# GpSimd's weight pieces held back, and tokens rounded straight from PSUM, ahead of a dense mixture of experts

**Profiler page.** How to read it: one execution, slowest core, us unless ns; L and a number is a source line. 1 busy time by engine, 2 the same in 40 slices (tenths; PEclk the granted TensorE clock), 3 DMA queues, 4 the chain that set the end, 5 groups by cost and what they waited for, 6 DMA issues and landing times.

```text
span 215.7 us, 3897 instructions; the slowest of 8 cores (213.2 to 215.7 us)
## 1 busy us (share of the span) xinstructions
PE 197.4 (91%) x1380; PEld 164.9 (76%) x1380; DVE 164.5 (76%) x336; ACT 131.4 (61%) x253; POOL 81.9 (38%) x100
## 2 busy tenths in 40 slices
PE   5769999999999998999879999888998999999994
PEld 1659976789988895667757779687798989868884
DVE  0265988787784898885987956948679998999882
ACT  2125785675470689664568765644287799958750
POOL 0030723444240111660527674664204508944100
PEclk9999999999999999999999999969999999999999
DMA  5997560000033000000251330312200000000001
GB/s 92 233 237 179 177 176 6 5 0 5 0 97 100 0 0 3 0 2 0 55 131 49 97 100 0 99 41 71 86 5 0 3 0 0 0 3 2 0 0 49
DMA packets 15289, 11.33 MB, mean 53 GB/s; under 512 B 3541, under 2 KB 13327, under 8 KB 15271
## 3 DMA queue, kind: packets, MB, share of 16 engines
q1 hardware_dynamic: 15271, 11.10, 19.6%
HBM read 10.83 MB, written 0.26 MB: 51 GB/s over the span
## 4 chain that ended last, share of the span: by engine, by line
PE 63%; DVE 18%; ACT 6%; issue 5%; DMA 4%; POOL 1%; SPq 1%; ACTq 0%; DVEq 0%
PE banks L75 12%; PE banks L77 11%; PE banks L76 11%; PE banks L550 6%; PE banks L520 5%; PE banks L502 5%; DMA x<-in_x 4%; PE banks L443 3%; DVE x_mx L1441 2%; DVE f_hl L1749 2%; DVE x_prob L1448 2%; DVE x_rs L1454 1%; DVE kp_l L1500 1%; PE banks L613 1%; DVE bn L1413 1%
## 5 line engine op out<-in xcount | busy, mean ns | idle before, releaser
L1885 POOL TENSOR_TENSOR x_prob<-x_prob,x_ri 128x308 f32<-128x308 f32 x32 | 22.0, 707 | 34.2 <-DVE x_ri L1456 34.2
L1749 DVE TENSOR_TENSOR f_hl<-f_h,f_hh 128x512 fp32r<-128x512 f32 x32 | 31.2, 985 | 2.4 <-ACT f_hh L1314 1.8
L1307 ACT ACTIVATE f_h<-banks,f_cols 128x256 f32<-128x256 f32 (+1 forms) x48 | 24.4, 544 | 10.1 <-PE banks L77 9.8
L1878 POOL TENSOR_TENSOR f_w_l<-raw,f_w_h 128x512 fp32r<-128x512 f32 x16 | 21.1, 1321 | 11.9 <-ACT f_w_h L1081 11.9
L75 PE MATMUL banks<-f_hh,f_w_h 128*128 128x256 f32 (+1 forms) x58 | 20.4, 352 | 1.5 <-DVE f_hl L1749 0.8
L1115 ACT COPY x_pT<-banks 77x512 f32<-77x512 f32 x32 | 17.1, 583 | 7.2 <-PE banks L502 7.1
L75 PE MATMUL banks<-xh,f_w_h 128*128 128x256 f32 (+1 forms) x58 | 20.2, 348 | 0.8 <-ACT f_h L1182 0.4
L76 PE MATMUL banks<-f_hl,f_w_h 128*128 128x256 f32 (+1 forms) x58 | 19.3, 333 | 0.0
L76 PE MATMUL banks<-xl,f_w_h 128*128 128x256 f32 (+1 forms) x58 | 19.3, 333 | 0.0
L77 PE MATMUL banks<-f_hh,f_w_l 128*128 128x256 f32 (+1 forms) x58 | 19.2, 331 | 0.0
L502 PE MATMUL banks<-ident,x_prob 128*77 128x128 f32 x128 | 18.5, 286 | 0.7 <-POOL x_prob L1885 0.4
(11 more groups left out here) (241 smaller groups left out, 507.0 us busy)
## 6 DMA issues: line engine op xcount, KB each, us to landing
raw<-in_L_ffn_W SPq DMA_DIRECT2D x8, 512.0 KB, 4.0
wo<-in_L_xattn_Wo SPq DMA_DIRECT2D x2, 512.0 KB, 7.8
raw<-in_L_xattn_Wk SPq DMA_DIRECT2D x2, 384.0 KB, 6.2
raw<-in_L_xattn_Wv SPq DMA_DIRECT2D x2, 384.0 KB, 7.1
raw<-in_L_xattn_Wq SPq DMA_DIRECT2D x2, 256.0 KB, 7.9
f_h<-in_L_ffn_up_w SPq DMA_DIRECT2D x1, 512.0 KB, 7.9
f_h<-in_L_ffn_down_w SPq DMA_DIRECT2D x1, 512.0 KB, 5.2
raw<-in_L_xattn_Wq SPq DMA_DIRECT2D x1, 512.0 KB, 6.5
```

The source lines that it names most:

```text
L1307: last = S_.activation(h1[:, s % RING1, hs], bank(s % 2, P, hs.stop - hs.start, hs.start), ACT.Relu, bias=cols[:, c:c + 1])
L1749: V.tensor_tensor(hl1[:, b], h1[:, b], hh1[:, b].bitcast(F32), ALU.subtract).then_inc(M["h_lo"], 1)
L1878: G.tensor_tensor(lo[0:rows, ws], raw[0:rows, s, piece * BANK:(piece + 1) * BANK], hi[0:rows, ws].bitcast(F32), ALU.subtract).then_inc(RAW ...
L1885: G.tensor_tensor(prob[:, j % 3, hs], prob[:, j % 3, hs], ri[:, j % 2, hs].unsqueeze(2).broadcast_to([P, HALF, NK]), ALU.mult).then_inc(X[ ...
```

**Timings so far.**

| | before |
|---|---|
| median of 3 runs | 216.9 us (216.41 to 217.47) |
| the profiled execution, its own time | 217.56 us |
| its span, slowest core | 215.7 us (cores: 213.2 to 215.7) |
| TensorE matmul busy | 197.4 us, 91% |
| VectorE busy | 164.5 us, 76% |
| ScalarE busy | 131.4 us, 61% |
| GpSimd busy | 81.9 us, 38% |
| mean granted TensorE clock, core by core | 0.976 to 1.000 |

**Computes.**

```python
x = x + xattn0(layernorm(x), ctx)         # 16 heads of 64, 77 keys
x = x + moe0(layernorm(x))                # routed experts, relu squared
x = x + xattn1(layernorm(x), ctx)         # as xattn0: softmax(q k^T / 8) v, then Wo
# the last block, on t = layernorm(x); x here is [4, 128, 128] for each core
q, k, v = t @ Wq + bq, t @ Wk + bk, t @ Wv + bv
t = t + (softmax(q @ k^T / sqrt(128)) @ v) @ Wo + bo
gates = softmax(t @ Wg + bg)                              # 8 experts, all of them used
h = relu(einsum('bsh,ehd->bsed', t, W1) + b1)             # 512 wide
y = einsum('bse,bseh->bsh', gates, einsum('bsed,edh->bseh', h, W2) + b2)
x = x + (t + y)
```

**Change tried.** GpSimd's piece 6 waits until the first pair is normalised, and piece 9 until the first pair's softmax is done. The tokens' high part is written by ScalarE from PSUM, the low part by VectorE from PSUM, and the float32 copy in SBUF follows on ScalarE; the same goes for the hidden tokens. ScalarE, in place of VectorE, copies the attended heads of item 7. VectorE's gate rows come after the first hidden tokens, and the split of the experts' second bias comes later by itself.

```diff
 def attended_on_act(L, j):
-    return L == 1 and j < ITEMS - 2
+    return L == 1 and j != ITEMS - 2
 def second_half(b):
...
                     pe.wait_ge(M["gT_hi"], 1)
                     pe.wait_ge(M["gT_lo"], 1)
                     pe.wait_ge(M["x2T_sb"], NPAIR)
+                    pe.wait_ge(M["x2T_lo"], NPAIR)
                 elif u == LEAD // 2:
                     pe.wait_ge(M["acc_set"], 1)
                 else:
...
                     need(act, X[L]["pv_psum"], j - 1)
                     S_.copy(pT[:, j % 2, HALF * odd:HALF * (odd + 1)].rearrange("k m t -> k (m t)"), bank(4 + odd, NK, BANK)).then_inc(X[L]["t_sb"], 1)
+            def attended(L, j):
+                _, half, bp, _ = of_item(j)
+                act.wait_ge(X[L]["pv_psum"], j + 1)
+                S_.copy(oT[:, half * HALF:(half + 1) * HALF, bp], by_batch(bank(6, P, BANK), HALF)).then_inc(X[L]["oT_sb"], 1)
+
             def slot(L, k, before_exp, after_exp):
                 if 2 <= k < ITEMS + 2 and (L, k) != (0, 2):
                     weights_T(L, k - 2)
                 before_exp(k)
                 if 2 <= k < ITEMS + 2 and attended_on_act(L, k - 2):
-                    act.wait_ge(X[L]["pv_psum"], k - 1)
-                    half, bp = of_item(k - 2)[1:3]
-                    S_.copy(oT[:, half * HALF:(half + 1) * HALF, bp], by_batch(bank(6, P, BANK), HALF)).then_inc(X[L]["oT_sb"], 1)
+                    attended(L, k - 2)
                 if (L, k) == (0, 1):
                     for n in range(2):
                         values(0, n, values_bank(0, n))
...
                 if k == 8:
                     f1_tokens(0)
                     w_hi(7)
+                    f1_tokens_sb(0)
                     f1_queries(0)
             def f1_tokens(pr):
                 b, ts = BANK1["tokens"][pr], slice(pr * PW, (pr + 1) * PW)
                 act.wait_ge(M["xnT_psum"], pr + 1)
+                S_.copy(xh[:, ts], bank(b, P, PW)).then_inc(M["xT_hi"], 1)
+
+            def f1_tokens_sb(pr):
+                b, ts = BANK1["tokens"][pr], slice(pr * PW, (pr + 1) * PW)
+                act.wait_ge(M["xT_lo"], pr + 1)
                 S_.copy(xT[:, ts], bank(b, P, PW)).then_inc(M["xT_sb"], 1)
             def f1_queries(pr):
...
             def f1_hidden(pr):
                 b, ts = BANK1["x2T"][pr], slice(pr * PW, (pr + 1) * PW)
                 act.wait_ge(M["x2T_psum"], pr + 1)
+                S_.copy(xh[:, ts], bank(b, P, PW)).then_inc(M["x2T_hi"], 1)
+
+            def f1_hidden_sb(pr):
+                b, ts = BANK1["x2T"][pr], slice(pr * PW, (pr + 1) * PW)
+                act.wait_ge(M["x2T_lo"], pr + 1)
                 S_.copy(xT[:, ts], bank(b, P, PW)).then_inc(M["x2T_sb"], 1)
             def f1_gate_exps(pr):
...
                 weights_T(1, ITEMS - 1)
                 w_hi(8)
                 f1_exps(0)
+                attended(1, ITEMS - 1)
                 w_hi(9)
                 f1_weights_T(0)
                 f1_hidden(0)
+                f1_hidden_sb(0)
             def f1():
                 f1_relu(0)
                 f1_tokens(1)
                 f1_hi(0)
+                f1_tokens_sb(1)
                 f1_relu(1)
                 f1_gate_exps(0)
                 f1_relu(2)
...
                 f1_weights_T(1)
                 w_hi(11)
                 f1_relu(6)
+                f1_hidden(1)
                 f1_hi(6)
-                f1_hidden(1)
+                f1_hidden_sb(1)
                 f1_relu(7)
                 f1_gate(0)
                 f1_gate_exps(1)
...
                 dve.wait_ge(X[1]["sim"], ITEMS)
                 V.tensor_scalar(gT[:], sel_raw[:, 0:TOK], 0.0, None, ALU.mult).then_inc(M["small_hi"], 1)
                 V.tensor_copy(sel[:], sel_raw[:]).then_inc(M["small_hi"], 1)
+
+            def f1_bias2_rows():
                 dve.wait_ge(M["small_hi"], 5)
                 V.tensor_copy(b2_h[0:E1], b21[:]).then_inc(M["small_hi"], 1)
                 V.tensor_copy(b2_h[LOW:], b21[:]).then_inc(M["small_hi"], 1)
...
             def f1_tokens_lo(pr):
                 ts = slice(pr * PW, (pr + 1) * PW)
-                dve.wait_ge(M["xT_sb"], pr + 1)
-                V.tensor_copy(xh[:, ts], xT[:, ts]).then_inc(M["xT_hi"], 1)
                 dve.wait_ge(M["xT_hi"], pr + 1)
-                V.tensor_tensor(xl[:, ts], xT[:, ts], xh[:, ts].bitcast(F32), ALU.subtract).then_inc(M["xT_lo"], 1)
+                V.tensor_tensor(xl[:, ts], bank(BANK1["tokens"][pr], P, PW), xh[:, ts].bitcast(F32), ALU.subtract).then_inc(M["xT_lo"], 1)
             def f1_values(pr):
                 dve.wait_ge(M["v_psum"], pr + 1)
...
             def f1_hidden_lo(pr):
                 ts = slice(pr * PW, (pr + 1) * PW)
-                dve.wait_ge(M["x2T_sb"], pr + 1)
-                V.tensor_copy(xh[:, ts], xT[:, ts]).then_inc(M["x2T_hi"], 1)
                 dve.wait_ge(M["x2T_hi"], pr + 1)
-                V.tensor_tensor(xl[:, ts], xT[:, ts], xh[:, ts].bitcast(F32), ALU.subtract).then_inc(M["x2T_lo"], 1)
+                V.tensor_tensor(xl[:, ts], bank(BANK1["x2T"][pr], P, PW), xh[:, ts].bitcast(F32), ALU.subtract).then_inc(M["x2T_lo"], 1)
             def f1_gate_maxima(pr):
                 bs = slice(PAIR * pr, PAIR * (pr + 1))
...
             def f1_start():
                 f1_maxima(0)
                 f1_softmax(0)
-                attended(1, ITEMS - 1)
                 updated(1, 2)
-                f1_gate_rows()
                 f1_hidden(0)
                 updated(1, 3)
                 moments(3, 1, (X[1]["x_upd"], NB))
             def f1():
                 f1_hidden_lo(0)
+                f1_gate_rows()
                 normalise(3, 1)
                 f1_gate_maxima(0)
                 f1_tokens_lo(1)
+                f1_bias2_rows()
                 f1_lo(0)
                 f1_values(1)
                 f1_gates(0)
...
                 if k == 7:
                     rstds(3, 0)
                 normed(1, k - 1)
+                if k == 7:
+                    pool.wait_ge(LN["xn"], 3 * NB + PAIR)
                 w_lo(k - 1)
             def with_bias(pr):
...
             with_bias(0)
             w_lo(8)
+            pool.wait_ge(M["att"], 1)
             w_lo(9)
             rstds(3, 1)
             with_bias(1)
```

**After the run.** The kernel now needs 0.94% less time.

| | before | after |
|---|---|---|
| median time | 217.19 us (4 runs, 216.41 to 217.6) | 215.09 us (4 runs, 214.88 to 215.54) |
| profiled execution, its own time | 217.56 us | 215.11 us |
| its span, slowest core | 215.7 us | 213.3 us |
| VectorE / ScalarE busy | 164.5 / 131.4 us | 160.5 / 133.1 us |

The kernel after takes 0.9906 of the time before, 95% interval 0.9878 to 0.9933: about 2.0 us less. The forecast was 215.0 us.

What follows compares the result with a forecast made beforehand. It took a serial path from about 137 to 154 us as the bound, no engine being full there. Savings of 0.95 + 0.8 + 0.3 = 2.05 us less 0.3 gave net about 1.8: 215.0 us, range 213.6 to 216.3.

Steps and rivals of the forecast that it cites:

- 1.8 us of path: Serial path, about 137 to 154 us: 2.05 us of savings less 0.3 given back, net about 1.8.
- First collision: First pair's normalising on VectorE, 1.61 us beside GpSimd's weight piece: holding the piece back takes about 0.9 us off.
- the tokens' rounding: Tokens' low part from PSUM, one ScalarE copy ahead: mostly under TensorE's work; 0.9 to 1.0 us together with normalising.
- Second collision: Softmax's last multiply, 1.47 us beside GpSimd's pieces: holding the second takes about 1.1 off; 0.8 counted with ScalarE's heads copy.
- ScalarE's copy of the last heads: Last attention heads: removes TensorE's 0.40 us wait; of 1.5 us with the multiply, 0.8 counted, TensorE's queue then limiting.
- the cast ahead of the experts: First expert's weight load, waiting 0.66 us for VectorE's cast: cast, a copy's delay and gate rows leave the path, 0.3 us.
- Given back later: ScalarE's four longer turns, and gate and bias rows between VectorE's later steps: 0.3 us back.
- The clock: Granted clock 0.58 from 142 to 146 us: shorter gap may gain 1 us, new gap lose 1; no net weight.
- The way to the other side: Gate rows delay second normalising, ScalarE's copies delay ReLUs, new clock drop: all 1.8 us lost, 217.4 us; slower 0.05.

**Why the prediction was right in its time, and wrong in two of its terms.**

The forecast was 215.0 us; 215.09 was measured. The median fell by 2.1 us, made of two parts that the runs separate: about 0.9 us from TensorE's clock, which no longer falls near 143 us, and about 1.3 us of shorter path. The shorter path is the larger cause. Against a core of the kernel before that kept its clock, the way from the first pair's normalising to the reciprocal in its softmax is 0.89 us shorter and the way from there to the second pair's normalising 1.24, and 0.86 is given back net among the experts. The forecast had 1.8 us of path and nothing for the clock. Two misses cancelled, so that it came within 0.1 us of the time was luck.

- **First collision (normalising beside GpSimd's weight piece) and the tokens' rounding, 0.95 us forecast.** The size was right: the stretch from the start of normalising to the reciprocal is 0.89 us shorter, 7.47 for 8.36. The step "with the piece held back about 0.9 comes off" was wrong. With GpSimd's two waits alone, put into the kernel before, normalising fell from 1.61 to 0.59 us and the stretch stayed as it was, 8.35 against 8.36 us: ScalarE must first end its two copies of transposed attention weights before it takes the tokens, which left 0.45 us of the gain, and the cast that followed ran into GpSimd instead (0.74 us for 0.29), which took the rest. With the rounding from PSUM and without the waits the stretch takes 7.65 to 7.67 us, 0.7 less, and the wait adds 0.2 on top of it. The long operation had slack behind it that the sum didn't look for.
- **Second collision (the softmax's last multiply beside GpSimd's pieces), ScalarE's copy of the last heads and the cast ahead of the experts, 0.8 + 0.3 us forecast.** The mechanism held and the size nearly: 1.24 us up to the second normalising. The multiply waited for GpSimd. With the change's new rounding but neither GpSimd's wait ahead of piece 9 nor ScalarE's copy of the last heads it took 1.58 us, ending 0.28 us behind GpSimd's second piece; with either it took 0.42 or 0.43. But wait and copy do the same work: the stretch from the reciprocal to the second pair's normalising is 7.38 us with neither, 6.22 with the wait, 6.04 with the copy, 6.05 with both. The 0.40 and 0.66 us that the forecast took off are waits of TensorE's weight loads; in the same trace the matmuls behind them waited 0.16 and 0.26. How much of the 1.24 the cast ahead of the experts is, no run separates. The copy protects because it pushes ScalarE's cast of the weight piece, and with it GpSimd's, behind the multiply.
- **Given back later, 0.3 us forecast.** This term was mis-sized: 0.86 us came back. The largest part is none of the costs that were named: the float32 copy of the second pair's hidden tokens now waits for the low part, and TensorE idled 1.12 us for it ahead of the gate logits, 0.16 before. With that copy put ahead of the low part, 0.77 us of the path went away and the kernel took 214.39 us, 0.9845 (0.9809 to 0.9880) of the kernel before. Some cost stays even then: between the first two scalings by the gates 3.81 us for 3.31, and 35.4 for 35.1 in the last stretch. One candidate is a wait that the change adds: with the copy put ahead, the product that writes the hidden tokens' PSUM bank still waits 0.42 us for the low part, which reads that bank. The moved gate and bias rows are another. They came with every kernel that had the new rounding, so no run tells the two apart, and what is left stays open.
- **The clock, no net weight forecast.** The forecast named this gain, 1 us if a shorter gap spares the drop, and its size held; giving it no weight was the step that left most out. Before, five of eight cores fell to a granted clock of 0.66 to 0.77 between 141 and 146 us, and a core that fell took 1.6 us longer to the softmax's reciprocal (9.98 against 8.36). After, none did. Fillers in the two gaps of the kernel before, and nothing else, made it 0.9959 (0.9941 to 0.9978) of its time, 0.9 us. The new rounding with neither the waits nor ScalarE's copy agrees: its path is 0.1 to 0.3 us longer than before, no core fell, and it was still faster, 0.9971 (0.9948 to 0.9994), which is 0.1 to 1.1 us.
- **The way to the other side** named the moved gate rows, ScalarE's copies and a new clock drop. The rows did not delay that normalising: it came 1.24 us sooner. A copy of ScalarE did cost, though not by delaying the ReLUs but by the wait above, and no new drop came in this stretch.

In the Trainium skill, page "SBUF — State Buffer", section "Who interferes with whom", a VectorE instruction with two inputs in SBUF contends with a GpSimd instruction that reads SBUF, and the lock on the ports that the two share is exclusive; one with at most one input in SBUF doesn't contend, outside its two-port modes. The trace agrees: the multiply with both inputs in SBUF began 1.30 us before GpSimd's end and took 1.58, while the low part with one input in PSUM took 0.42 us beside GpSimd's normalising of weights. The section says that whoever issues first holds the ports for the whole instruction. On core 2 of the kernel before that is what is seen: GpSimd's piece began at 147.83, the multiply at 147.93, and it was the multiply that waited; where the multiply took 1.58 us, the two were recorded 0.01 us apart and the order can't be read. It names casts in a two-port mode as contending too; the cast went from 0.29 to 0.74 us beside GpSimd, and whether it ran in that mode no run shows.

That the float32 copy and the low part can't simply read the same PSUM bank at the same time is told by the Trainium skill, page "PSUM — Partial Sum Buffer", section "PSUM bank collisions raise a hardware error"; no run here shows it. In the faster order the two are still one after the other, the copy first.

**What to carry to other kernels.**

An operation that a collision stretches is worth only what the next operation in line can use: look for what its reader was doing at that time, here ScalarE's two copies, and for what the operations behind it will then meet, before counting its full 1.0 us. Two protections of the same operation are not two gains, and a new order that frees an engine early can put a reader late in the list of the slower one: check for each moved write who reads it next. And where cores of one kernel differ by more than a per cent in one stretch, compare cores with the same granted clock, or the clock's share is booked on the change.

**What the runs showed of the hardware.**

The clock fell on some cores and not on others behind the same idle gaps. Core 7 of the kernel before kept 1.00 with these (timeline), and then lost about the same time at the multiply as all others (1.58 us; 1.47 to 1.58 elsewhere):

```profile
139.94 0.44 PE L820 MATMUL banks<-ident,xn 128*128 128x128 f32 x2 [0.90 <-DVE xn L1421]
...
142.05 0.36 PE L75 MATMUL banks<-xh,f_qk_h 128*128 128x256 f32 x1 [0.65 <-issue]
...
146.84 1.58 DVE L1699 TENSOR_TENSOR f_att<-f_att,f_sinv 128x256 f32<-128x256 f32 x1
```

Cores 2 and 3, with the same list, fell. With one gap of 0.91 us alone (the change without GpSimd's waits) all eight cores kept the clock; with gaps of 0.75 and 0.83 us (GpSimd's waits alone, in the kernel before) six fell. Between such gaps TensorE ran only transposes and matmuls of 77 rows by 64 columns, so that two gaps are what makes it fall was not tested apart from that work. On core 3 of the kernel before, successive matmuls of 256 columns started 0.12 us apart until 142.02 and 0.21 us apart from there: the higher level, 2.4 GHz, and the lower, 1.2 GHz.
